# Rounding FFN weights on ScalarE by an added constant and a sign, and one C product in thirds

### What is the reference?

```python
def weight_quant(w):
    scale = 1.0 / jnp.maximum(jnp.mean(jnp.abs(w)), EPS_Q)
    return jnp.clip(jnp.round(w * scale), -1, 1) / scale
...
xs = jnp.cumsum(dB_u * dA_cumsum, axis=1) / (dA_cumsum + 1e-12)
y = jnp.einsum('bldn,bln->bld', xs, C)
return y + u * D
...
h = bitlinear(x, w_in, g_in)
up, gate = jnp.split(h, 2, axis=-1)
y = jax.nn.silu(gate) * up
return bitlinear(y, w_out, g_out)
```

### What does the change do?

The passes over the FFN weights leave VectorE and GpSimd. ScalarE, behind the decays of the last pair, computes weight x scale + constant, then the sign of that less the constant, straight into the bf16 weights. On GpSimd the B product of pair 3 now comes ahead of the C product of pair 1. The C product of pair 6 is cut into three, one for each channel group, and TensorE waits for each third.

```diff
@@ GpSimd
+            P.memset(minus_magic[:, :], -MAGIC)
@@ times_c(p)
+                if p == PAIRS - 2:
+                    for m in range(CT):
+                        P.tensor_tensor(w[:, m], w[:, m], c_rows[:, p, :], ALU.mult).then_inc(sem("c_pool"), 1)
+                    return
@@
             times_b(1)
-            pool.wait_ge(sem("f_in_low"), 2)
-            P.tensor_scalar(f_in_tmp[0:F, 2 * FH:4 * FH], f_in_tmp[0:F, 2 * FH:4 * FH], 1.0, MAGIC, ALU.min, ALU.add
-                            ).then_inc(sem("f_rounded"), 1)
             times_c(0)
-            pool.wait_ge(sem("f_out_low"), 1)
-            P.tensor_scalar(f_out_tmp[:, :], f_out_tmp[:, :], 1.0, MAGIC, ALU.min, ALU.add).then_inc(sem("f_rounded"), 1)
+            times_b(3)
             times_c(1)
-            times_b(3)
             times_c(2)
@@ TensorE, accumulate(p)
                 for m in range(CT):
+                    if p == PAIRS - 2:
+                        pe.wait_ge(sem("c_pool"), p + 1 + m)
@@
-            pe.wait_ge(sem("f_ready"), 3)
+            pe.wait_ge(sem("f_ready"), 2)
@@ ScalarE, behind the last decays
-            act.wait_ge(sem("f_rounded"), 3)
-            for half in range(2):
-                A.activation(f_in_q[:, half, :], f_in_tmp[0:F, 2 * FH * half:2 * FH * (half + 1)], ACT.Copy, bias=-MAGIC
-                             ).then_inc(sem("f_ready"), 1)
-            A.activation(f_out_q[:, :, :].rearrange("p g n -> p (g n)"), f_out_tmp[:, :], ACT.Copy, bias=-MAGIC
+            act.wait_ge(sem("wscale_ready"), 1)
+            A.activation(f_in_tmp[:, :], f_in_raw[:, :], ACT.Copy, scale=wscale[0:F, 0:1], bias=MAGIC).then_inc(sem("f_rounded"), 1)
+            A.activation(f_out_tmp[:, :], f_out_raw[:, :], ACT.Copy, scale=wscale[:, 1:2], bias=MAGIC).then_inc(sem("f_rounded"), 1)
+            act.wait_ge(sem("f_rounded"), 1)
+            A.activation(f_in_q[:, :, :].rearrange("p k n -> p (k n)"), f_in_tmp[:, :], ACT.Sign, bias=minus_magic[0:F, :]
+                         ).then_inc(sem("f_ready"), 1)
+            act.wait_ge(sem("f_rounded"), 2)
+            A.activation(f_out_q[:, :, :].rearrange("p g n -> p (g n)"), f_out_tmp[:, :], ACT.Sign, bias=minus_magic[:, :]
                          ).then_inc(sem("f_ready"), 1)
@@ VectorE: the calls that did this work
-            scale_in_weights(0)
-            scale_in_weights(1)
...
-            scale_out_weights()
-            round_in_weights()
```

More of the change, by code:

```diff
@@ L98, in early_fusion @@
         keep = sb("keep", [128, CT * NB, L])
-        minus_half = sb("minus_half", [128, 1])
+        minus_half, minus_magic = sb("minus_half", [128, 1]), sb("minus_magic", [128, 1])
         Aneg, Ahalf = sb("Aneg", [128, NS, CT]), sb("Ahalf", [128, NS, CT])
@@ L878, in _ @@
             normalize(0, h[:, 0, :])
[L881 to L893, removed]
             dve.wait_ge(sem("turned0"), 1)
```

### What did one profiled run look like?

One profiled execution on the slowest core, in us unless ns is written; L12 is line 12 of the kernel. 1 busy time (PEld: TensorE's weight loads), 2 busy tenths in 40 slices (PEclk: granted clock), 3 DMA queues, 4 the chain that ended last, 5 costly groups with the idle time before them and its releaser, 6 DMA issues. The chain is left out here.

```text
span 100.5 us, 1515 instructions; the slowest of 8 cores (96.2 to 100.5 us)
## 1 busy us (share of the span) xinstructions
PE 82.7 (82%) x520; PEld 71.9 (72%) x520; DVE 72.7 (72%) x136; ACT 61.1 (61%) x160; POOL 45.0 (45%) x44
## 2 busy tenths in 40 slices
PE   5966989998999996649679996849898399998970
PEld 5756966868799884439479985848887298967840
DVE  0000439765689689999999259999999995899980
ACT  5000012785188499799999990999999950147030
POOL 6000340000420040399999999957499900222400
PEclk9999999999999999995555999999999999999998
DMA  2889999981000002598000000000000000000002
GB/s 63 154 219 243 236 228 198 226 207 46 0 0 3 0 11 29 117 346 372 2 0 0 0 0 0 0 0 7 0 0 0 0 0 0 0 0 7 0 0 59
DMA packets 3138, 6.97 MB, mean 69 GB/s; under 512 B 458, under 2 KB 1724, under 8 KB 3036
## 3 DMA queue, kind: packets, MB, share of 16 engines
q1 hardware_dynamic: 3132, 6.89, 27.2%
HBM read 6.72 MB, written 0.16 MB: 69 GB/s over the span
## 5 line engine op out<-in xcount | busy, mean ns | idle before, releaser
L506 PE MATMUL PS<-out_ring,eighth 128*128 128x192 f32 x96 | 19.3, 358 | 5.9 <-POOL out_ring L298 5.9
L506 PEld LDWEIGHTS PS<-out_ring,eighth 128*128 128x128 f32 x96 | 17.2, 208 | 7.0 <-POOL out_ring L298 7.0
L298 POOL TENSOR_TENSOR out_ring<-out_ring,c_rows 128x1152 f32<-128x1152 f32 x7 | 18.4, 2624 | 3.3 <-DVE out_ring L1029 3.3
L348 PE MATMUL PS<-ones 128*128 128x128 f32 x116 | 18.2, 306 | 1.0 <-DVE ones L817 1.0
L741 ACT ACTIVATE guard_ring<-later,Ahalf 128x192 f32<-128x192 f32 x48 | 17.3, 440 | 0.6 <-DVE later L989 0.6
L348 PEld LDWEIGHTS PS<-ones 128*128 128x128 f32 x116 | 16.4, 216 | 1.6 <-DVE ones L817 1.0
L487 PE MATMUL PS<-ones 128*128 128x128 f32 x80 | 13.5, 308 | 2.5 <-DVE PS L1012 1.5
L487 PEld LDWEIGHTS PS<-ones 128*128 128x128 f32 x80 | 11.7, 213 | 4.5 <-DVE PS L1012 1.7
L1012 DVE TENSOR_TENSOR_SCAN PS<-decay_ring,PS 128x1152 f32<-128x1152 f32 x5 | 12.8, 2562 | 0.5
L730 ACT ACTIVATE decay_ring<-delta_pad,Aneg 128x190 f32<-128x190 f32 x30 | 10.8, 439 | 0.0
L252 POOL TENSOR_TENSOR rstd<-rstd,minus_half 64x1 f32<-64x1 f32 (+1 forms) x2 | 1.1, 557 | 20.2 <-DVE rstd L828 20.2
(11 more groups left out here) (164 smaller groups left out, 135.7 us busy)
## 6 DMA issues: line engine op xcount, KB each, us to landing
raw_or_gate<-in_f_in_dram SPq DMA_DIRECT2D x1, 768.0 KB, 12.0
c_rows<-c_by_pair SPq DMA_DIRECT2D x1, 768.0 KB, 8.5
patch_sb<-in_patches_dram SPq DMA_DIRECT2D x2, 320.0 KB, 7.3
w_in_sb<-in_w_in_dram SPq DMA_DIRECT2D x1, 576.0 KB, 14.2
w_mix_sb<-in_w_mix_dram SPq DMA_DIRECT2D x1, 432.0 KB
f_out_raw<-in_f_out_dram SPq DMA_DIRECT2D x1, 384.0 KB, 12.8
c_rows<-c_by_pair SPq DMA_DIRECT2D x2, 192.0 KB, 5.8
b_rows<-b_by_pair SPq DMA_DIRECT2D x1, 384.0 KB, 6.7
```

Source lines behind the costliest of these rows:

```text
L298: P.tensor_tensor(w, w, c_rows[:, p, :].unsqueeze(1).broadcast_to([128, CT, 2 * T]), ALU.mult).then_inc(sem("c_pool"), 1)
L348: return pe.matmul(o_, l_, r_, start=start, stop=stop)
L506: ins = pe.matmul(y_ps[m], eighth[:, :], out_ring[:, p % RING, m, :, s, :], start=False, stop=(p, s) == (PAIRS - 1, 1), skip_group_check=True)
```

### How fast was the old version?

| what | value |
|---|---|
| time, median of 3 runs | 104.17 us |
| the profiled execution's own time | 102.41 us |
| its span, slowest core (2) | 100.5 us |
| spans of the 8 cores | 96.2 to 100.5 us |
| mean granted TensorE clock of the cores | 0.922 to 0.965 |
| busy: TensorE, VectorE | 82.7 us (82%), 72.7 us (72%) |
| busy: ScalarE, GpSimd | 61.1 us (61%), 45.0 us (45%) |

### What did the forecast say?

From 42 us on VectorE was taken to bound the kernel. The wait for pair 3 (3.06 us) and the tail (0.7) summed to 3.8 us, taken as 3.4 for other cores: 100.8 us, range 99.8 to 102.2.

### What happened to the run time?

Change in run time: -5.8%.

The change took the kernel from 103.97 us to 98.45 us (medians); the ratio is 0.942, with a 95% interval of 0.930 to 0.954. Measured again it was 99.76 against 104.41 us, ratio 0.943 (0.934 to 0.952). The forecast of 100.8 us had the side right and too little of the size.

The account below looks back on a forecast made before the run.

Parts of the forecast that it names:

- VectorE's wait goes whole: Ahead of the scan of pair 3: VectorE's 3.06 us wait for GpSimd's B product was to vanish entirely.
- the 0.4 us taken off: Sum of 3.8 us taken as 3.4, because other cores nearly as slow may hold a shorter gap.
- 0.7 us from thirds at the last accumulation: TensorE's tail: pair 6 summed under the last scan, only one third of pair 7 (0.70 us) following; 0.7 us goes.
- Half clock named only as a danger of the change: Tail: TensorE, fed in shorter bursts, is granted the half clock, giving 106 us; chance of slower 0.05.
- ScalarE's longer list is hidden: ScalarE's four weight passes take some 5.7 us, 2.8 more than before, ending before TensorE or the residual want it.
- Nothing from VectorE's own weight passes: VectorE's weight passes leave too, but stood in waits for ScalarE and TensorE; counted as nothing.

### Why the prediction had the side right and the size wrong

The kernel became 5.5 us faster (103.97 to 98.45 us, ratio 0.942, interval 0.930 to 0.954), where 3.4 us were forecast. The main cause is that 6.4 us of weight rounding left GpSimd: VectorE's wait ahead of the scan of pair 3, 2.76 us on the mean core and up to 4.13 us on one, is 0.00 us after the change on all eight. The second cause is TensorE's clock: three of eight cores had lost it in the last 24 matmuls of the scan (5.85 us for 4.17), and none does now. With 0.3 us at the very end these make 3.8 us on the mean core; what makes 5.5 of it on the slowest is shown only in part.

- **VectorE's wait goes whole: right, and taking the size down was the slip.** The prediction counted 3.06 us, from one core, and took 0.4 us off its sum because other cores might wait less. With the roundings in place the wait was 2.46 us at least and 4.93 us at most over 24 cores of three profiles, and on the core that ended last in each it was 2.92 to 3.46 us. On half of the 24 cores it follows the landing of the B rows, behind which GpSimd had 17 us of work in a row; on the others it stayed at 2.46 to 2.48 us. So 3.06 us was a fair size, and the 0.4 us taken off is that much of the 2.1 us missed.
- **0.7 us from thirds at the last accumulation: wrong, 0.07 us by that way.** The prediction let only one third of pair 7 follow the last guard. TensorE needs 2.22 us for pair 7 and starts when the first third is guarded, so VectorE's three guards (1.49 us) are not what it waits for. From the last scan to the second gated product, a core at full clock went from 5.59 to 5.52 us.
- **Half clock named only as a danger of the change: the wrong way round.** It was in the kernel before. Ahead of the last two accumulations TensorE idled 1.66 us; on three of eight cores the granted clock then fell to 0.5 and cost 1.68 us. With five more products whose result nobody uses put into that wait, and nothing else changed, the kernel took 103.3 against 104.3 us and no core lost its clock; with the thirds alone it took 103.5 (ratio 0.990, interval 0.985 to 0.996) and none did; with the rest of the change made and the thirds left out, three of eight did again. The forecast was built on a core that had kept its clock, though the clock of each core by stretch showed 0.76 to 0.81 at this place on the three others. Those three took 58.9 to 59.0 us from the first scan to the end of the span, the core that was counted 57.96; after the change every core takes 54.3 to 54.5. This is the step that failed: a full clock ahead of the change, and a thirds' gain sized by the wrong path.

That the prediction's sum before the deduction, 3.06 + 0.7 = 3.8 us, is also what the mean core gained is luck: most of the 0.70 us gained in the last accumulations is clock, which the sum put at nothing.

The Trainium skill (TensorE: Matmul & The Clock Gate, Part 1) says that a throttled clock is TensorE's resting state and that activity releases it. The trace agrees: less idle time ahead of the run, by whichever means, kept 1.0 in these stretches, on all 40 cores.

- **ScalarE's longer list is hidden: right.** The four passes took 5.5 us and left 2.08 us free; no table load came with the sign.
- **Nothing from VectorE's own weight passes: right.** After the change VectorE waits 1.55 and 1.36 us for ScalarE where they stood, and the first scan starts at the same time (40.82 and 40.86 us, means of eight cores).
- **Not foreseen: 0.33 us at the very end**, from the last VectorE instruction to the end of the span (2.70 to 2.37 us on the mean core). It came with the thirds alone and with the rest of the change without them, and not with the idle products or the new order alone. SyncE's last wait, for TensorE, is 0.5 us in the one case and 0.2 in the other; why is open.

Together that is 2.76 + 0.70 + 0.33 = 3.8 us for the mean core in the two first profiles; with the mean waits of 3.2 to 3.4 us seen in two other profiles with the roundings in place it is 4.3 to 4.4, near the 4.4 us by which the mean span of a core fell over several executions (99.5 to 95.1 us). The span of the slowest core fell by 6.2 us there (102.3 to 96.1). Part of that is that the cores became alike: from the first scan to the end of the span they took 57.3 to 59.0 us before and 54.3 to 54.5 after, so a core could gain up to 4.6 us. The rest is not shown by any trace. It may lie in longer waits than the profiled executions had, or ahead of the first scan, where the change left the mean start as it was (40.82 and 40.86 us) and where chance weighs: the changed kernel with GpSimd's old order took 54.5 us from the first scan on, on every core, and still 102.1 us in all, with one core starting its first scan at 46.16 us.

The order of GpSimd's products mattered little to VectorE once the roundings were gone: with the old order the changed kernel's wait for pair 3 is 0.1 us. Its time (102.1 against 104.3 us, ratio 0.975, interval 0.961 to 0.989) is worse than this accounts for, and that stays open. With the new order alone, the roundings kept, the wait moved ahead of pair 4 (3.08 us on the mean core) and the kernel took 104.3 against 104.4 us (ratio 0.988, interval 0.980 to 0.996).

### What carries over to other kernels?

On several cores, read the row that carries the sum on every core before it is counted: the slowest sets the time, and a wait that one late transfer lengthens, or a clock that some cores lose, can weigh there in full. Work moved off an engine that feeds the bottleneck can also take late transfers off the path, which makes the cores more alike: after the change one core's GpSimd started its first product 0.86 us behind VectorE's first scan, as the B rows landed late, and no wait for pair 3 came of it. Before a part's tail is sized, compare the rate of the producer with that of the consumer: splitting a producer brings no earlier end where the consumer is the slower one.

### What did the runs show of the hardware?

GpSimd took 3.65 us for one pass (minimum, then add) over 96x1024 f32 that VectorE did in 0.68 us on the other half of the same tile, 5.4 times as long; for a B product it took 2.63 us, with B in SBUF, where VectorE took 1.35 for its own B products of the same size, with B in PSUM, 1.9 times. The two passes of the kernel before, GpSimd's on core 0 and VectorE's on core 2:

```profile
43.97 3.65 POOL L317 TENSOR_SCALAR tmp_or_up<-tmp_or_up 96x1024 f32<-96x1024 f32 x1
```

```profile
34.73 0.68 DVE L888 TENSOR_SCALAR tmp_or_up<-tmp_or_up 96x1024 f32<-96x1024 f32 x1
```

The Trainium skill (GPSIMD Engine Reference, 4.1 Engine selection) puts two-input operations at about half VectorE's rate and one-input operations roughly at line rate. The first agrees with the 1.9 here; the one-input pass differs, with 5.4, and the measurement decides.

Behind a wait of TensorE of 1.66 to 1.68 us ahead of the last two accumulations, the clock fell on a third of the cores (8 of 24). In the two cores looked at by stretch (core 1 before, core 2 with the thirds undone) it stood at 1.0 through the wait and fell some 0.2 to 0.4 us after the matmuls had begun (worked out from the mean of 0.66 over the 2 us in which they began). The length of the wait alone does not decide it: ahead of the accumulation of pair 3 the kernel before waited 1.61 to 1.62 us on all eight cores and ran it at 1.0, and with the thirds alone one core ran pair 2's at 0.58 behind a wait of 0.99 us.
